# A graph network in four passes: where TensorE's four products of the next quad stand against two transposes of a finished chunk

## What was changed

In slots 197 to 206, TensorE makes the factors of three of the four tiles of the next quad before it turns the sums of the ripe chunk, and those of the fourth tile after it turns x. Before, it turned the sums first, and made two tiles on either side of the turn of x. In slots with no ripe chunk the order of the instructions on TensorE stays the same.

```diff
@@ first_pass on TensorE
                     sums = ripe(q, 1) if static(q) else []
                     late = ripe(q, 2) if static(q) else []
-                    for c in sums:
-                        turn_sums(c)
                     more = not (static(q) and q == NQ - 1)
                     ahead = (q + 1, i if k < GQ - 1 else i + 1, (k + 1) % GQ)
                     if more:
-                        factors(*ahead, range(2))
+                        factors(*ahead, range(3))
+                    for c in sums:
+                        turn_sums(c)
                     for c in late:
                         turn_x(c)
                     if more:
-                        factors(*ahead, range(2, TQ))
+                        factors(*ahead, range(3, TQ))
                     for c in late:
                         pool_x(c)
```

## The computation

```python
# _L0_gnn_ref
Q_h = (x @ Wq + bq).reshape(N, H, D)
K_h = (x @ Wk + bk).reshape(N, H, D)
V_h = (x @ Wv + bv).reshape(N, H, D)
E = (edge_attr @ We + be).reshape(-1, H, D)
score = K_h[src_idx] * Q_h[dst_idx] / jnp.sqrt(jnp.asarray(D, x.dtype)) * E
score = jnp.exp(jnp.clip(score.sum(-1, keepdims=True), -5.0, 5.0))
msg = V_h[src_idx] * score
wV = jax.ops.segment_sum(msg, dst_idx, num_segments=N)
Z = jax.ops.segment_sum(score, dst_idx, num_segments=N)
h_out = wV / (Z + 1e-06)
...
x = _layernorm(x + _L0_gnn_ref(...), axis=-1)
...
```

## The kernel as it stood

| what | value |
|---|---|
| profiled execution | 5119.21 us, span 5117.4 us |
| mean granted clock of TensorE | 0.811 |
| busy: TensorE, VectorE, GpSimd, ScalarE | 68%, 62%, 59%, 30% |
| `factors`, lines 755 and 756 | 1664 passes each, lines 755 from 49.2 to 1440.0 us |

### One profiled run, no edit

How to read it: one execution, slowest core, us unless ns; L and a number is a source line. 1 busy time by engine, 2 the same in 40 slices (tenths; PEclk the granted TensorE clock), 3 DMA queues, 4 the chain that set the end, 5 groups by cost and what they waited for, 6 DMA issues and landing times.

```text
span 5117.4 us, 73837 instructions
## 1 busy us (share of the span) xinstructions
PE 3493.7 (68%) x23274; PEld 3014.1 (59%) x23274; DVE 3185.6 (62%) x4887; ACT 1554.0 (30%) x5102; POOL 3043.5 (59%) x3198
## 2 busy tenths in 40 slices
PE   6566666676755666666665787777774677777775
PEld 6566666666755655665563566555554455555554
DVE  3555555555655555555557777777774677777775
ACT  1121222212233333333335332122113333333333
POOL 4555555555536666666664666666665556666664
PEclk7667676767668777777777799999996799999997
DMA  6555555555533333322321211111112111111111
GB/s 192 153 144 144 142 144 143 144 139 147 144 93 83 83 83 83 84 82 83 83 82 51 52 38 39 40 40 40 40 39 60 42 37 38 39 39 40 40 39 45
DMA packets 369201, 418.61 MB, mean 82 GB/s; under 512 B 225184, under 2 KB 283155, under 8 KB 368733
## 3 DMA queue, kind: packets, MB, share of 16 engines
q0 software_dynamic: 127744, 237.31, 19.0%
q1 hardware_dynamic: 241085, 176.58, 13.1%
HBM read 393.83 MB, written 19.77 MB: 81 GB/s over the span
## 4 chain that ended last, share of the span: by engine, by line
DVE 30%; another core or an unknown queue 24%; PE 23%; issue 12%; POOL 7%; ACT 3%; DMA 1%; SPq 1%; ACTq 0%; DVEq 0%; POOLq 0%
DVE spare L1619 12%; PE bank L742 8%; POOL rows L644 6%; PE bank L941 6%; DVE same L1383 4%; DVE first_only L1383 2%; DVE first_only L1522 2%; PE bank L756 2%; DVE prod L1452 2%; DVE score L1454 2%; DVE prod L1450 1%; PE bank L755 1%; PE bank L839 1%; DVE first_only L1391 1%
## 5 line engine op out<-in xcount | busy, mean ns | idle before, releaser
L1619 DVE TENSOR_TENSOR spare<-bank,first_only 128x2816 bf16<-128x2816 f32 (+14 forms) x536 | 1180.1, 2202 | 409.1 <-remote 287.8
L644 POOL DMA_INDIRECT rows<-kv_table,src_idx x832 | 790.4, 950 | 612.6 <-DVE msg L1462 356.7
L941 PE MATMUL bank<-acc_max,spare 128*128 128x288 bf16 x6048 | 898.8, 299 | 321.2 <-issue 248.4
L644 POOL DMA_INDIRECT rows<-pair_table,src_idx x832 | 787.3, 946 | 515.9 <-issue 208.1
L644 POOL DMA_INDIRECT rows<-h_table,src_idx x748 | 707.4, 946 | 456.1 <-issue 205.2
L742 PE MATMUL bank<-same,rows 128*96 128x128 f32 x4992 | 762.3, 303 | 283.1 <-issue 104.2
L644 POOL DMA_INDIRECT rows<-ci_table,src_idx x748 | 707.8, 946 | 414.4 <-issue 194.0
L941 PEld LDWEIGHTS bank<-acc_max,spare 128*128 128x128 bf16 x6048 | 593.3, 102 | 567.6 <-issue 312.8
L1046 ACT COPY acc<-bank 96x511 f32 (+1 forms) x832 | 479.1, 576 | 1343.6 <-remote 1063.9
L742 PEld LDWEIGHTS bank<-same,rows 128*96 128x96 f32 x4992 | 673.1, 185 | 342.6 <-issue 292.2
L742 PE MATMUL bank<-same,msg 128*105 128x128 f32 x1664 | 359.9, 386 | 391.2 <-ACT acc L1048 378.2
(11 more groups left out here) (185 smaller groups left out, 4336.7 us busy)
## 6 DMA issues: line engine op xcount, KB each, us to landing
first_only<-in_attr_cols SPq DMA_DIRECT2D x104, 384.0 KB
first_only<-q_table SPq DMA_DIRECT2D x832, 48.0 KB
first_only<-rank_rows SPq DMA_DIRECT2D x104, 256.0 KB
first_only<-keep_rows SPq DMA_DIRECT2D x104, 192.0 KB
rows<-kv_table,src_idx POOLq DMA_INDIRECT x832
rows<-pair_table,src_idx POOLq DMA_INDIRECT x832
rows<-ci_table,src_idx POOLq DMA_INDIRECT x748
rows<-h_table,src_idx POOLq DMA_INDIRECT x748
```

The costliest lines, as they stand in the source:

```text
L644: pool.indirect_dma_start(rows[:, k, j, 0:width], None, table, bass.IndirectOffsetOnAxis(ap=src_idx[:, t:t + 1], axis=0)).then_inc(rows_in ...
L941: mm = pe.matmul(bank[g % 2][:, 0:PARTS * F], found[:, t, :], exact(t)[:, 0, :], start=(t == 0), stop=(t == NT - 1), skip_group_check=True)
L1619: dve.tensor_tensor(found[:, lo:hi, :], away[g % 2].rearrange("p (o e) -> p o e", o=1).to_broadcast([P, hi - lo, P]), over(hundreds[:, lo: ...
```

## On the chip

The kernel needs nearly the same time, 0.22% more.

| | before | after |
|---|---|---|
| median of 29 runs each | 5124.66 us | 5135.86 us |
| lowest to highest | 5106.63 to 5137.92 us | 5109.55 to 5150.06 us |
| profiled execution, span | 5119.21 us, 5117.4 us | 5138.05 us, 5136.2 us |
| mean granted clock, profiled execution | 0.811 | 0.804 |

The ratio of after to before is 1.0022, with a 95% interval of 1.0012 to 1.0032: slower by about 11 us, 6 to 16 by the interval. The number of instructions is the same, 73837.

A forecast was written before the change was run, and what follows sets the result against it. Each slot was taken as one loop through four engines, delayed by a later turn. 9.4 us lost, less 1 us for slot 198 and 2 us for the clock, gave about +6 us: 5129 us, range 5119 to 5137 us.

The forecast's parts named there:

- A later turn delays the whole slot.: Slots 197 to 206, about 90 us: each one loop through four engines, only TensorE's idle time ahead of the turn fillable.
- Three tiles take 2.5 us, against 0.92 us to be filled: 1.5 us a slot at the half clock, 0.2 us at the full one, 9.4 us in eight slots.: Slots 199 to 206: turn 1.5 us later in six half-clock slots, 0.2 us in two full-clock ones, 9.4 us together.
- Slot 197's factors are made for nothing, 1 us given back in slot 198.: Slot 197 had 4.73 us idle; VectorE's turn there starts as before, and 1 us is given back in slot 198.
- A lighter load lifts the clock: 2 us off.: TensorE is busy for a smaller share of each slot, so more may run at the full clock: 2 us off.
- The likeliest side.: Whole kernel time: within 0.2% given 73%, slower by over 0.2% 22%, faster by over 0.2% 5%.
- The way to the other side: Higher clock makes most slots some 1.5 us shorter, slot 197's gap is filled: about 8 us earlier, 5115 us; faster 5%.

## Afterwards

### Why the prediction was right, and where its terms were off

**The outcome and its cause.** The change made the kernel slower by 0.22% (5124.66 to 5135.86 us, ratio 1.0012 to 1.0032). From slot 199 to slot 206 (a slot is the step of the first pass in which TensorE sums one quad's messages) each slot is one loop: sums on TensorE, addition to `acc` on ScalarE, turn of sums on TensorE, VectorE's normalisation, roots and then the copy of x on ScalarE, pool product on TensorE, next sums. Three tiles of factors (TensorE's products for the next quad) ahead of the turn delay the turn, the loop carries the delay round, and eight slots went from 73.28 to 83.33 us. The run that shows it: with ScalarE's copy put ahead of the roots, which takes VectorE's work out of the loop, the changed kernel did the eight slots in 63.60 us and the kernel before in 67.41 us. At like clock it is 63.60 us (0.74) against 79.99 us (0.73) in a second trace of the changed kernel. The same late turn then costs nothing. Of the 3.8 us by which the changed order is then ahead, slots at the half clock show 1.0 us each (8.47 against 9.51 us); in the rest two waits of 2.4 us on ScalarE that the profile doesn't name weigh against the old order. The whole times of these later runs, on other occasions and with 12 runs each, are too coarse for 10 us; that the loss of the medians comes from this stretch rests on the traces.

**"A later turn delays the whole slot."** Right. The loss is ahead of the turn: from the sums to the turn the eight slots took 21.22 us before and 31.23 us after. The time from the turn to the pool product went from 41.20 to 39.29 us, and that from the pool product to the next sums from 10.86 to 12.81 us, which cancel. Less exact was that the wait ahead of the turn is the only thing to be filled: 5.8 us of TensorE's waiting stood ahead of the pool product even before.

**"Three tiles take 2.5 us, against 0.92 us to be filled: 1.5 us a slot at the half clock, 0.2 us at the full one, 9.4 us in eight slots."** Right in the mechanism, and nearly so for a slot at the half clock: at 0.50 in both traces a slot went from 9.90 to 11.21 us, 1.3 us. That the sum, 10.05 us, lies so near 9.4 is in part luck, because two errors cancel. The six slots that had been put at 1.5 us each, 9.0 us, lost 6.3 us; the granted clock was higher than before in five of them, by up to 0.19. The two that had been put at 0.2 us each lost 2.4 and 1.3 us, 3.7 us and not 0.4. That term rested on slots that stay at the full clock, and in two traces of the changed kernel none did: 0.88 was the most that one was granted, and these two fell from 0.97 to 0.53 and from 0.96 to 0.82. The time from sums to turn was at least 3.2 us, against 2.07 and 2.05 us before. Two more runs bear out the reasoning by the idle time: with one tile of factors ahead of the turn (0.84 us, less than the wait) the eight slots took 72.98 us, nothing more than before, and with all four tiles ahead a slot took 0.3 to 0.5 us more than with three at like clock.

**"Slot 197's factors are made for nothing, 1 us given back in slot 198."** A gain came, but hardly any of it was kept: 0.2 us instead of 1. From slot 197's turn to the next sums the time fell from 4.16 to 1.59 us, a gain of 2.57 us; slot 198 then grew from 10.56 to 12.96 us. The prediction had not seen what takes it back: the factors now come so early that TensorE waits for VectorE's one-hot picks, which stand behind its work on the chunk. In the changed kernel:

```profile
1354.28 0.45 DVE L1391 TENSOR_SCALAR first_only<-first_only,iota_col 128x512 f32<-128x512 bf16 x1
...
1354.98 0.71 PE L755 MATMUL bank<-weights,first_only 97*128 97x96 f32 x2 [1.48 <-issue]
```

From slot 197's turn to slot 199's sums this trace gained 0.2 us. In the second trace of the changed kernel the same stretch took 17.71 us, 3.0 us more than before's 14.72, with one wait of 6.31 us for the same picks, themselves late after 4.46 us that VectorE waited for something the profile calls only "remote". What that was is left open.

**"A lighter load lifts the clock: 2 us off."** Not borne out as a gain over before. The clock granted over the eight slots was 0.66 before and 0.66 after in the first pair, 0.73 in the second trace of the change: it rose in five of the six slots that had been at 0.50 to 0.65 and fell in the two that had been at 0.96 and 0.97. The term had no row behind it, and no run shows a gain of 2 us; without it the forecast would have been 5131 us instead of 5129. Slot 207, which has no factors and the same order in both, took 8.69 us before at a clock of 0.74 and 9.90 us after at 0.50.

**The likeliest side.** The prediction put most weight, 73%, on a change within 0.2% and 22% on slower by more. The measured 0.22% lies just over that line, with an interval on both sides of it. The direction held, and so did the range of 5119 to 5137 us, by 1.1 us. Part of the distance is the start: the forecast was added to 5122.87 us, the median of 3 runs, and 29 runs gave 5124.66 us. The size was taken too low, 6.4 us by its terms against 11.1 us in the traces: 2 us by the term for the clock, 1.2 us by slot 207, 0.8 us by the gain that slot 198 took back, and 0.65 us by the eight slots.

**The way to the other side**, that a higher clock and slot 197's filled wait bring the end forward, did not come: the clock over the stretch did not rise in the first pair, and the filled wait was returned one slot later.

The Trainium skill, Perfetto Trace Analysis, section Optimization Strategy, advises to find the gaps on the engine one optimises for and what ends them, and then to make that come sooner. The traces agree. TensorE was the busiest engine of the stretch (59.35 of 73.28 us). Filling its gaps ahead of the turn, from 7.6 us to none, made the stretch 10 us longer, because the gap lay on a loop that the filling work made longer. Making what ended its wait ahead of the pool product come sooner, ScalarE's copy, took that wait from 24.4 to 1.3 us and the stretch from 83.33 to 63.60 us.

### What to carry to other kernels

Before work is moved into a wait, compare its length with the wait: what fits (one tile of 0.84 us into 0.92 us) is free, and what sticks out is paid by all that hangs on the instruction behind it. If that instruction feeds a loop through other engines, look first for the place where the loop closes by program order alone: here ScalarE's copy stood behind roots that it did not need, and moving it shortened the stretch by 6 us in the old order and by 20 us in the new one. An order can be the worse one with such a loop closed (by 10 us here) and no longer so with it open, so the two edits are to be tried together. What is won in 70 us of a kernel of 5100 us need not be seen in its time: with the copy moved the kernel took 5064.5 us in the old order and 5059.82 us in the new one, against 5065.15 us without the move, all within the noise of these runs.

### What the runs showed of the hardware

The granted clock did not follow how full TensorE's time was in the way that was expected. With the turn of sums first and the factors of the next quad split three and one about the turn of x, TensorE was busy 8.9 of 9.9 us in each of three slots on end, and all three were held at 0.50. With all four tiles of factors ahead of the turn of sums, the slots had 3.8 us of idle time ahead of the pool product and were granted 0.65 to 0.85. The busy share is in part an effect of the clock and not its cause: the same work kept TensorE busy for 8.9 us of a slot at 0.50 and for 4.8 us of one at 1.0. The changed kernel was granted 0.66 and 0.73 over the same eight slots in two executions, which took 83.33 and 79.99 us; a comparison by one trace should be made slot by slot at like clock.

Whole times differ more from one occasion to the next than by the change: the kernel before took 5124.66 us in the first comparison, and 5065.15 and 5061.05 us on the two chips of the experiments. That difference is over five times the effect studied, and no run shows its cause; only times taken side by side compare.
